# Running the first feed-forward block in pairs of tiles, with five of its expert units inside the scan

## The chip, the cores and the metric

The kernel runs on the 8 cores of one Trainium2 chip. Every core works on its own, without exchanging data: core 2s handles the first 256 tokens of sequence s, core 2s+1 the second 256 with the first 256 as a prefix. The metric is the device time of the slowest core in microseconds (us). The engines of a core are TensorE (PE), VectorE (DVE), ScalarE (ACT), GpSimd (POOL) and SyncE (SP, which issues the DMAs). Each has its own instruction queue and executes it in order; engines wait for each other through semaphores.

## The reference, cut to what matters

Four sub-blocks follow one another, each `x = x + block(layernorm(x))`, on 4 sequences of 512 tokens of width 256:

```python
x = x + mamba(layernorm(x))        # convolution, selective scan with 16 states, out projection
x = x + ffn(layernorm(x))          # the block that this change is about
x = x + ssd(layernorm(x))          # state-space block, 64 heads, in chunks of 32 tokens
x = x + ffn(layernorm(x))

def ffn(x):                        # D = 256, E = 8 experts, the top 2 count
    logits = x @ router_w + router_b
    weights of the two largest by softmax, 0 for the other six
    h = x @ expert_w[e] + expert_b[e]            # all 8 experts, [256, 256] each
    combined = sum_e weight_e * silu(h_e)
    y = x + combined @ proj_w + proj_b
    return norm_w * y / sqrt(mean(y * y) + 1e-6)
```

## The kernel before

The program has two blocks of instructions, with all engines joined between them: `phase_mamba_ffn` (the mamba block and the first feed-forward) and `phase_ssd_ffn` (the rest). In each block every engine's queue is an order written out by hand. 128 tokens are a tile; the 512 tokens of a core are tiles 0 to 3.

**The scan.** The 512 tokens go in two halves of two tiles, and each half takes 16 steps, one per state. A step on DVE is two scan instructions (L1367) and one multiplication that prepares the next step (`inject`, L1356). PE broadcasts the input row of two steps ahead (L1026) and adds up the step two back (`accumulate`, L1036). POOL multiplies the step's states by C (`read_out`, L913), ACT computes the decays (L1212). The buffers between them are rings: three banks of PSUM for the broadcast, six for the decays, four for the states and their products. The last read-out is done by DVE (`read_out_last`, L1386), then DVE gates the half (L1377), PE projects it (`out_proj`, L1060), DVE adds it to x (`add_output`, L1395).

**The feed-forward of a tile.** DVE computes the layernorm statistics (L558 to L565), POOL the reciprocal root (`scales`, L422), DVE normalises to z (L570). PE transposes z (`turn_z`, L446). ACT copies it out twice (`take_zT`, L518 in 16 bits and L519 in 32), DVE computes the 16-bit remainder (`rest_of_z`, L576). PE computes the logits (`router`, L457 and L458), DVE ranks them in a chain of small instructions (`route`, L585 to L611), ACT takes a tanh, DVE makes the gates (`weigh`, L626 and L632). The eight experts go in four units of two (`experts(i, j)`: tile i, unit j): seven matmuls (L479 and L482) into one bank of 512 columns, emptied by a Silu on ACT (L532). DVE adds up six experts with their gates (`combine`, L653 and L656). The last two are mixed in on PE by diagonal matrices that POOL makes (`diagonals`, L429; `mix`, L489 and L496). ACT copies the result (`take_cT`, L539), PE projects it (L507 and L508), DVE adds z (`add_input`, L664), ACT squares (L549), POOL takes the root (`rms`, L437 and L438), DVE scales and adds to x (`finish`, L671 and L674).

**How they overlap.** Tiles 0 and 1 are ready during the second half of the scan. PE runs the units (0,0), (0,1) and (0,2) between the steps 10, 11 and 13, and the other 13 after the scan. Tile by tile the queue after the scan is: `experts(0,3)`, `out_proj(1)`, `experts(1,0)`, `mix(0)`, then units with a turn, a mix, a projection or a router between them. The expert units use two banks for the units 0 to 7 and four banks after that.

**Other work in that stage.** The input weights of the state-space block are split into a high and a low 16-bit part, for two row blocks k: `high_ssd(k)` on ACT (L285) and `low_ssd(k)` on DVE (L290). POOL clears 13 constants of that block (`clear`, L1542; one of them has 4096 columns) and cuts 12 masks (`select`, L1561), in the region of memory that the scan used. DVE derives five small tensors from them (`masks`, L1570 to L1576).

**The start of the second block.** PE: `mix(3)`, `project(3)`, then the transposes for the state-space block. DVE: `finish(2)`, the statistics of tiles 0 to 2, `add_input(3)`, the normalising, `finish(3)`.

Of the kernel before, what the change touches and what calls it, by code (L numbers as in the profile page):

```python
# [9 lines left out]
ALU = mybir.AluOpType  # L10
# [284 lines left out]
class Ffn:  # L295
# [11 lines left out]
    def __init__(self, nc, ctx, groups, x_res, ident, bias, weights, scale, n_few):  # L307
# [31 lines left out]
        self.above = sb("above", [P, E, E])  # L339
        self.equal = sb("equal", [P, E, E])  # L340
        self.rank = sb("rank", [P, 2, E])
        self.picked = sb("picked", [P, E])
        self.mid = sb("mid", [P, 2])
        self.th = sb("th", [P, 2, E])
        self.wt = sb("wt", [P, E])
# [50 lines left out]
    def use_banks(self, turn_bank, mix_banks, out_bank, h_banks):  # L396

        self.turned = turn_bank[:, 0:KD * P]
# [22 lines left out]

    def diagonals(self, pool, i):
# [16 lines left out]
    def turn_z(self, pe, i):  # L442
        nc = self.nc
        pe.wait_ge(self.s_z, i + 1)
        for k in range(KD):
            mm = nc.tensor.transpose(self.turned[:, k * P:(k + 1) * P], self.z[:, i % NT, k * P:(k + 1) * P], self.ident[:])  # L446
        mm.then_inc(self.s_zt, 1)

    def router(self, pe, i):
        nc, q = self.nc, i % 2  # L450
        pe.wait_ge(self.s_zT, i + 1)
        if i == 0:
            pe.wait_ge(self.s_const, 7)
            pe.wait_ge(self.weights.router, 16)
        rps = self.turned[:, 0:self.E]
        for k in range(KD):
            nc.tensor.matmul(rps, self.zT[:, q, k, :], self.weights.w_r[:, k, :], start=(k == 0), stop=False)  # L457
        nc.tensor.matmul(rps, self.ones[:], self.bias.parts[:, self.bias.RB:], start=False, stop=True).then_inc(self.s_r, 1)  # L458

    def ring(self, unit):  # L460
        return 2 if unit < self.n_few else len(self.h_banks)

    def h_bank(self, unit):
        n = self.ring(unit)
        return self.h_banks[len(self.h_banks) - n + unit % n]

    def experts(self, pe, i, j):
# [3 lines left out]
        wait_if(pe, self.s_s, unit - self.ring(unit) + 1)  # L471
# [41 lines left out]
    def take_zT(self, act, i):  # L513
        nc, q = self.nc, i % 2
        act.wait_ge(self.s_zt, i + 1)
        wait_if(act, self.s_h, self.NJ * (i - 1))
        turned = self.turned.rearrange("p (k t) -> p k t", k=KD)
        nc.scalar.activation(self.zh[:, q], turned, ACT.Copy, scale=self.scale.Z_UP)  # L518
        nc.scalar.activation(self.zT[:, q], turned, ACT.Copy).then_inc(self.s_zT, 1)  # L519
# [22 lines left out]
    def square(self, act, i):  # L542
# [5 lines left out]
        wait_if(act, self.s_rr, i - 1)  # L548
        self.nc.scalar.activation(self.sq[:], self.y[:, q, :], ACT.Square, scale=D ** -0.5,  # L549
# [23 lines left out]
    def rest_of_z(self, dve, i):  # L573
        q = i % 2
        dve.wait_ge(self.s_zT, i + 1)
        self.nc.vector.scalar_tensor_tensor(self.zl[:, q], self.zT[:, q], self.scale.Z_UP, self.zh[:, q], ALU.mult,  # L576
                                            ALU.subtract).then_inc(self.s_zl, 1)
# [3 lines left out]
    def take_logits(self, dve, i):  # L581
        dve.wait_ge(self.s_r, i + 1)
        if i == 0:
            dve.wait_ge(self.s_const, 7)
        self.nc.vector.tensor_scalar(self.lg[:, i % 2, :], self.turned[:, 0:self.E], -0.5, None,  # L585
                                     ALU.mult).then_inc(self.s_lg, 1)

    def compare(self, dve, i):
        nc, q, E = self.nc, i % 2, self.E
        other, own = bc_mid(self.lg[:, q, :], E), bc_last(self.lg[:, q, :], E)  # L590
        dve.wait_ge(self.s_lg, i + 1)
        nc.vector.tensor_tensor(self.above[:], other, own, ALU.is_lt)
# [2029 lines left out]
```

## Time and profile before

| | |
|---|---|
| median of 3 runs | 244.84 us (244.38 to 245.25) |
| profiled execution, its own time | 244.76 us |
| its span (slowest core, core 3) | 242.7 us |
| spans of the 8 cores | 241.3 to 242.7 us |
| PE busy over the span | 198.9 us, 82% |
| DVE busy | 183.3 us, 76% |
| ACT busy | 116.2 us, 48% |
| POOL busy | 89.3 us, 37% |

The span goes from the first to the last instruction of the core; the device time has some 2 us around it. Times in rows are microseconds from the span's start. The scan's second half ends at about 115 us, the first block ends at 148.4 us. The busy shares are means over stages with different limits, so the argument rests on the rows of single stages.

### The profile page before, as it was taken

What the parts mean: (1) busy time and instruction counts of PE and PEld (TensorE: products, weight loads), DVE (VectorE), ACT (ScalarE), POOL (GpSimd) and SP (SyncE); (2) the same over time, 40 slices, a digit from 0 to 9 for tenths busy, and PEclk for the clock granted to TensorE, in tenths of its full rate; (3) what the DMA queues carried; (4) which work ended last, traced back from release to release, by engine and by line L of the source; (5) the groups of instructions that cost most, each with busy time, mean ns of one, the idle gap of its engine ahead of it and who ended that gap; (6) DMA issues with size and microseconds to landing.
All of it is one profiled execution on the core that took longest, in us unless ns stands there. A gap on an engine that the chain in (4) does not pass through costs nothing. (4 is left out here: it accounts for less than half of the span.)

```text
span 242.7 us, 3635 instructions; the slowest of 8 cores (241.3 to 242.7 us)
## 1 busy us (share of the span) xinstructions
PE 198.9 (82%) x1222; PEld 131.0 (54%) x1222; DVE 183.3 (76%) x431; ACT 116.2 (48%) x221; POOL 89.3 (37%) x134
## 2 busy tenths in 40 slices
PE   6589999875476596797999997899894999998981
PEld 6468576322122252342566564757693999974640
DVE  2257599999999989999869797748999529376542
ACT  8114699993668213522157532478730124323340
POOL 6134017754446426465784111202397000102111
PEclk9659999999957589999999999999977699999997
DMA  4879384310202030200000000000021210000000
GB/s 109 246 169 297 129 233 135 114 75 16 86 0 86 3 86 1 86 0 0 0 3 0 1 0 3 1 0 3 5 27 18 22 22 0 5 0 0 3 22 22
DMA packets 18588, 12.31 MB, mean 51 GB/s; under 512 B 11910, under 2 KB 17034, under 8 KB 18570
## 3 DMA queue, kind: packets, MB, share of 16 engines
q1 hardware_dynamic: 18570, 12.08, 18.2%
q8 instruction: 10, 0.16, 0.3%
q14 instruction: 8, 0.07, 0.1%
HBM read 11.25 MB, written 0.29 MB: 48 GB/s over the span
## 5 line engine op out<-in xcount | busy, mean ns | idle before, releaser
L913 POOL TENSOR_TENSOR shared_region<-shared_region,m_c_sb 128x512 f32<-128x512 f32 x31 | 39.3, 1266 | 18.6 <-DVE shared_region L1367 18.4
L1036 PE MATMUL m_yps<-shared_region,ident 128*128 128x512 f32 x64 | 37.6, 673 | 5.3 <-DVE m_g L1377 3.5
L1212 ACT ACTIVATE shared_region<-m_delta,m_a_neg 128x256 f32<-128x256 f32 x64 | 27.6, 496 | 13.7 <-DVE shared_region L1367 11.2
L1036 PEld LDWEIGHTS m_yps<-shared_region,ident 128*128 128x128 f32 x64 | 13.6, 218 | 10.4 <-issue 4.9
L1026 PE MATMUL m_Bps<-m_bc,m_sel 96*128 96x512 bf16 x22 | 9.3, 428 | 9.7 <-DVE shared_region L1367 9.7
L656 DVE SCALAR_TENSOR_TENSOR f_acc<-f_s,f_gate,f_acc 128x256 f32<-128x256 f32 x30 | 14.7, 491 | 3.1 <-ACT f_s L532 2.0
L1367 DVE TENSOR_TENSOR_SCAN shared_region<-shared_region,m_carry,m_Bps 128x256 f32<-128x256 f32 x22 | 15.8, 740 | 0.9
L1356 DVE TENSOR_TENSOR m_Bps<-m_u,m_Bps 128x512 f32<-128x512 f32 x22 | 14.9, 677 | 0.0
L1367 DVE TENSOR_TENSOR_SCAN shared_region<-shared_region,m_Bps 128x256 f32<-128x256 f32 x22 | 14.1, 674 | 0.8
L479 PE MATMUL m_front<-f_parts,f_zh 128*128 128x512 f16 x48 | 14.3, 379 | 0.4 <-ACT f_s L532 0.4
L909 POOL COPY m_carry<-shared_region 128x2 f32<-128x2 f32 x16 | 3.0, 185 | 30.1 <-DVE shared_region L1367 30.1
L1026 PEld LDWEIGHTS m_Bps<-m_bc,m_sel 96*128 96x128 bf16 x22 | 2.3, 104 | 20.3 <-DVE shared_region L1367 19.5
L532 ACT ACTIVATE f_s<-m_front,scale_back 128x512 f32<-128x512 f32 x12 | 8.1, 682 | 9.1 <-PE m_front L482 9.1
L1806 POOL TENSOR_TENSOR s_rr<-s_ms,shared_region 128x1 f32<-128x1 f32 x2 | 1.1, 546 | 30.1 <-DVE s_ms L2491 30.1
L2472 DVE SCALAR_TENSOR_TENSOR s_st<-s_st,s_ecs,s_sps 128x64 f32<-128x64 f32 x32 | 6.6, 275 | 6.7 <-PE s_sps L2023 6.6
L1984 PE MATMUL s_dps<-shared_region,s_mst 128*128 128x128 f32 x64 | 10.9, 324 | 0.2 <-DVE s_mst L2406 0.2
L1984 PEld LDWEIGHTS s_dps<-shared_region,s_mst 128*128 128x128 f32 x64 | 9.9, 230 | 1.1 <-DVE s_mst L2406 0.6
L986 PE MATMUL m_front<-m_xc,m_w_conv 128*128 128x256 f32 x32 | 9.5, 460 | 0.9 <-DMA m_conv_b<-in_L_attn_a_conv_b 0.9
L2231 ACT ACTIVATE s_e<-s_dps 128x512 f32<-128x512 f32 x8 | 4.8, 595 | 10.0 <-PE s_dps L1984 10.0
L479 PE MATMUL m_front<-f_parts,f_zl 128*128 128x512 f16 x24 | 9.1, 379 | 0.0
L83 ACT ACT_TABLE_LOAD x7 | 9.0, 1283 | 0.1
L986 PEld LDWEIGHTS m_front<-m_xc,m_w_conv 128*128 128x128 f32 x32 | 7.4, 239 | 2.9 <-ACT m_xc L1179 1.5
(404 smaller groups left out, 509.2 us busy)
## 6 DMA issues: line engine op xcount, KB each, us to landing
m_c_sb<-m_c_rows SPq DMA_DIRECT2D x8, 512.0 KB, 4.2
split_whole<-in_L_ffn_expert_w SPq DMA_DIRECT2D x8, 256.0 KB, 7.5
s_w_in<-in_L_attn_b_W_in SPq DMA_DIRECT2D x2, 656.0 KB, 7.6
m_w_conv<-in_L_attn_a_conv_w SPq DMA_DIRECT2D x1, 1024.0 KB, 9.3
x_res<-in_L_attn_a_x SPq DMA_DIRECT2D x2, 256.0 KB, 7.2
m_w_in<-in_L_attn_a_in_proj_w SPq DMA_DIRECT2D x1, 512.0 KB, 6.7
s_w_out<-in_L_attn_b_W_out SPq DMA_DIRECT2D x1, 512.0 KB, 8.8
shared_region<-s_y SPq DMA_DIRECT2D x32, 16.0 KB, 1.9
```

The costliest lines, as they stand in the source:

```text
L83: self.nc.scalar.activation(self.out[:, self.n:self.n + 1], self.one[:], func)
L479: nc.tensor.matmul(hps, z_part[:, q, k, :], self.weights.parts[:, j, w_part, k, :], start=(k == 0 and z_part is self.zh and w_part == 0), ...
L532: nc.scalar.activation(self.s[:, q, EB * j:EB * (j + 1), :].rearrange("p e n -> p (e n)"), self.h_bank(unit), ACT.Silu, scale=self.scale.b ...
L656: ins = nc.vector.scalar_tensor_tensor(acc, self.s[:, q, e, :], gate, acc, ALU.mult, ALU.add)
L913: nc.gpsimd.tensor_tensor(hc[:, step % NHC], hs[:, step % NHS], bc_mid(c_sb[:, quad % 2, n % NCQ, :], KD), ALU.mult).then_inc(s_hc, 1)
L986: mm = nc.tensor.matmul(bank_of(h, CV)[:, m * TH:(m + 1) * TH], w_conv[:, j, k, m * P:(m + 1) * P], xc[:, k, h * TH + j:h * TH + j + TH], ...
L1026: nc.tensor.matmul(bx[step % len(bx)], sel[:, n, :], bc_mid(bc3[:, h, :], KD), start=True, stop=True).then_inc(s_B, 1)
L1036: nc.tensor.matmul(yps[:].rearrange("p k t -> p (k t)"), ident[:], hc[:, step % NHC].rearrange("p k t -> p (k t)"), start=(n == 0), stop=( ...
L1212: ins = nc.scalar.activation(dA[:, step % NDA, m, :], delta[:, h, m, :], ACT.Exp, scale=a_neg[:, m, n:n + 1])
L1356: nc.vector.tensor_tensor(bank, u[:, h], bank, ALU.mult).then_inc(s_bx, 1)
L1367: ins = nc.vector.tensor_tensor_scan(hs[:, step % NHS, m, :], dA[:, step % NDA, m, :], bx[step % len(bx)][:, m, :], carry[:, n, m:m + 1] i ...
L1984: mm = nc.tensor.matmul(dps[:, j % 2, i, :], mst[:, m, hg * NQ:(hg + 1) * NQ, :].rearrange("p h s -> p (h s)"), tri_c[:].rearrange("p c t ...
```

## The change

- `turn_z`, `router`, `take_zT`, `rest_of_z`, `route` (with all its steps) and `weigh` take a number of tiles n. In the first feed-forward they run for tiles 0 and 1 together, and for 2 and 3 together: the elementwise ones as one instruction of twice the width (except the picking of the two experts, which accumulates per tile), the matmuls one tile after the other with a single hand-over. The transposed tiles have a column range each in the bank, the logits have 8 columns each. In the second feed-forward n is 1 as before.
- Within the scan the normalising moves from step 7 to 6, and the units (0,0), (0,1), (0,2), (0,3), (1,0) stand at the steps 9, 10, 12, 13, 14. After the scan PE goes straight to `out_proj(1)`, and has 11 units left.
- `high_ssd(0)` and `(1)` move to ACT's steps 3 and 4 of the scan. `low_ssd(0)` and `(1)` stand together on DVE, after four experts of tile 1 are added and ahead of `rest_of_z(2, 2)`.
- `clear` is cut in two: ten constants before `scales(1)`, the three others (the wide one among them) once all z are ready, then 6 selections, and the other 6 after `rms(1)`. `masks` moves into the second block, between the statistics of tiles 0 to 2 and `add_input(3)`.
- The bank of an expert unit is awaited by the last unit that used that very bank (`last_in_bank`).

The orders of the queues, where they change:

```diff
 # PE
-            ffn_pieces = {3: lambda: out_proj(0), 5: lambda: accumulate_skip(1), 7: lambda: turn_z(0),
-                          8: lambda: (pe.wait_ge(bias.placed, 96), ffn.router(pe, 0)),
-                          9: lambda: (pe.wait_ge(split.s_step, 4), turn_z(1)),
-                          10: lambda: (experts(0, 0), ffn.router(pe, 1)), 11: lambda: experts(0, 1),
-                          13: lambda: experts(0, 2)}
+            ffn_pieces = {3: lambda: out_proj(0), 5: lambda: accumulate_skip(1), 6: lambda: (pe.wait_ge(split.s_step, 4), turn_pair(0)),
+                          8: lambda: (pe.wait_ge(bias.placed, 96), ffn.router(pe, 0, 2)),
+                          9: lambda: experts(0, 0), 10: lambda: experts(0, 1), 12: lambda: experts(0, 2),
+                          13: lambda: experts(0, 3), 14: lambda: experts(1, 0)}
...
             accumulate(2 * NS - 1)
-            experts(0, 3)
             out_proj(1)
-            experts(1, 0)
+            experts(1, 1)
+            experts(1, 2)
+            experts(1, 3)
+            turn_pair(2)
             mix(0)
-            experts(1, 1)
-            turn_z(2)
             ffn.project(pe, 0)
-            experts(1, 2)
-            ffn.router(pe, 2)
-            experts(1, 3)
+            ffn.router(pe, 2, 2)
             experts(2, 0)
-            turn_z(3)
             mix(1)
             experts(2, 1)
             ffn.project(pe, 1)
-            ffn.router(pe, 3)
             experts(2, 2)
             experts(2, 3)
             experts(3, 0)
+            experts(3, 1)
             mix(2)
-            experts(3, 1)
+            experts(3, 2)
             ffn.project(pe, 2)
-            experts(3, 2)
             experts(3, 3)
 # ACT, from the scan's steps on
-                      7: lambda: ffn.take_zT(act, 0), 10: lambda: ffn.take_zT(act, 1), 12: lambda: (ffn.tanh(act, 0), ffn.silu(act, 0, 0), ffn.silu(act, 0, 1)),
-                      15: lambda: ffn.tanh(act, 1)}
+                      3: lambda: split.high_ssd(act, 0), 4: lambda: split.high_ssd(act, 1),
+                      6: lambda: ffn.take_zT(act, 0, 2), 11: lambda: ffn.silu(act, 0, 0), 12: lambda: ffn.silu(act, 0, 1),
+                      13: lambda: (ffn.tanh(act, 0), ffn.tanh(act, 1), ffn.silu(act, 0, 2)), 14: lambda: ffn.silu(act, 0, 3),
+                      15: lambda: ffn.silu(act, 1, 0)}
...
-            ffn.silu(act, 0, 2)
-            ffn.silu(act, 0, 3)
-            ffn.silu(act, 1, 0)
+            ffn.silu(act, 1, 1)
+            ffn.silu(act, 1, 2)
+            ffn.silu(act, 1, 3)
             ffn.take_cT(act, 0)
-            ffn.silu(act, 1, 1)
-            split.high_ssd(act, 0)
-            ffn.take_zT(act, 2)
-            ffn.silu(act, 1, 2)
+            ffn.take_zT(act, 2, 2)
+            ffn.silu(act, 2, 0)
             ffn.square(act, 0)
             ffn.tanh(act, 2)
-            ffn.silu(act, 1, 3)
-            ffn.silu(act, 2, 0)
-            split.high_ssd(act, 1)
-            ffn.take_zT(act, 3)
+            ffn.tanh(act, 3)
             ffn.take_cT(act, 1)
             ffn.silu(act, 2, 1)
+            ffn.silu(act, 2, 2)
             ffn.square(act, 1)
...
 # DVE after the scan
             read_out_last()
-            ffn.weigh(dve, 1)
             ffn.combine(dve, 0, stop=2)
             gate(1)
             ffn.combine(dve, 0, start=2)
             add_output(1)
             ffn.statistics(dve, 1)
+            ffn.combine(dve, 1, stop=1)
             ffn.normalise(dve, 2)
             ffn.normalise(dve, 3)
-            ffn.combine(dve, 1, stop=4)
-            ffn.rest_of_z(dve, 2)
+            ffn.combine(dve, 1, start=1, stop=4)
+            split.low_ssd(dve, 0)
+            split.low_ssd(dve, 1)
+            ffn.rest_of_z(dve, 2, 2)
+            ffn.combine(dve, 1, start=4)
             ffn.add_input(dve, 0)
-            ffn.route(dve, 2)
-            ffn.combine(dve, 1, start=4)
-            ffn.weigh(dve, 2)
+            ffn.route(dve, 2, 2)
             ffn.finish(dve, 0)
-            split.low_ssd(dve, 0)
-            ffn.rest_of_z(dve, 3)
+            ffn.weigh(dve, 2, 2)
+            ffn.combine(dve, 2, stop=2)
             ffn.add_input(dve, 1)
-            ffn.route(dve, 3)
-            ffn.combine(dve, 2)
-            ffn.weigh(dve, 3)
+            ffn.combine(dve, 2, start=2, stop=4)
             ffn.finish(dve, 1)
-            split.low_ssd(dve, 1)
-            const.masks(dve)
+            ffn.combine(dve, 2, start=4)
+            ffn.combine(dve, 3, stop=4)
             ffn.add_input(dve, 2)
-            ffn.combine(dve, 3)
+            ffn.combine(dve, 3, start=4)
 # POOL after the scan
-            const.clear(pool)
+            const.clear_first(pool)
             ffn.scales(pool, 1)
-            const.select(pool)
+            pool.wait_ge(ffn.s_z, 4)
+            const.clear_rest(pool)
+            const.select(pool, 0, 6)
             ffn.rms(pool, 0)
             ffn.diagonals(pool, 2)
+            ffn.diagonals(pool, 3)
             ffn.rms(pool, 1)
-            ffn.diagonals(pool, 3)
+            const.select(pool, 6, 12)
             ffn.rms(pool, 2)
```

## Rows read from the trace of the kernel before

**Rows 1.** Busy time by stretch: us, each engine's busy us (instructions), granted PE clock, DMA.
```profile
110.00:117.00 7.00, 5.20 (x15) 1.88 (x14) 6.68 (x19) 1.11 (x3) 3.78 (x4) 1.00 0.00 0
117.00:148.00 31.00, 30.20 (x165) 18.11 (x163) 25.31 (x69) 15.38 (x30) 14.24 (x35) 1.00 0.00 1
```

**Rows 2.** PE's instructions in order of time: start, us, engine, line, tiles, shapes.
```profile
98.51 1.02 PE L1036 MATMUL m_yps<-shared_region,ident 128*128 128x512 f32 x2
...
117.01 0.59 PE L479 MATMUL m_front<-f_parts,f_zh 128*128 128x512 f16 x2
...
118.53 1.89 PE L1060 MATMUL m_Bps<-m_w_out,m_g 128*128 128x256 f32 x8
...
121.77 0.61 PE L489 MATMUL m_mix_bank<-ident,f_acc 128*128 128x128 f32 x4
...
123.10 0.59 PE L479 MATMUL m_front<-f_parts,f_zh 128*128 128x512 f16 x2
...
124.84 1.03 PE L507 MATMUL m_mix_bank<-f_w_p,f_cT 128*128 128x256 f32 x4
...
125.82 0.60 PE L479 MATMUL m_front<-f_parts,f_zh 128*128 128x512 f16 x2
...
127.38 0.61 PE L457 MATMUL m_turn_bank<-f_w_r,f_zT 128*128 128x8 f32 x4
...
140.32 0.68 PE L489 MATMUL m_mix_bank<-ident,f_acc 128*128 128x128 f32 x4 [0.21 <-DVE f_acc L656]
...
147.04 0.38 PE L482 MATMUL m_front<-bias_parts,scale_bias_up 96*128 96x512 bf16 x1
```

**Rows 3.** The same view of ACT, at the end of the first block and just behind.
```profile
147.46 0.69 ACT L532 ACTIVATE f_s<-m_front,scale_back 128x512 f32<-128x512 f32 x1 [0.83 <-PE m_front L482]
150.22 0.38 ACT L539 ACTIVATE f_cT<-s_dps 128x256 f32<-128x256 f32 x1 [2.07 <-PE s_dps L496]
```

**Rows 4.** The same view of DVE, in the scan.
```profile
96.84 1.39 DVE L1367 TENSOR_TENSOR_SCAN shared_region<-shared_region,m_carry,m_Bps 128x256 f32<-128x256 f32 x2
...
98.91 0.75 DVE L1367 TENSOR_TENSOR_SCAN shared_region<-shared_region,m_carry,m_Bps 128x256 f32<-128x256 f32 x1
...
102.04 0.20 DVE L592 TENSOR_TENSOR f_above<-f_lg 128x64 f32<-128x64 f32 x1
102.16 0.22 DVE L593 TENSOR_TENSOR f_equal<-f_lg 128x64 f32<-128x64 f32 x1
...
115.30 0.69 DVE L1386 TENSOR_TENSOR shared_region<-shared_region,m_c_sb 128x512 f32<-128x512 f32 x1
```

**Rows 5.** The same view of DVE, behind the scan.
```profile
117.22 0.68 DVE L1377 TENSOR_TENSOR m_g<-m_yps,m_sz 128x512 f32<-128x512 f32 x1
...
120.52 0.69 DVE L1395 TENSOR_TENSOR x_res<-x_res,m_Bps 128x512 f32<-128x512 f32 x1 [0.60 <-PE m_Bps L1060]
...
123.46 0.75 DVE L570 TENSOR_SCALAR f_z<-x_res,f_mv,f_rstd 128x256 f32<-128x256 f32 x2 [0.82 <-POOL f_rstd L422]
...
132.35 1.57 DVE L290 SCALAR_TENSOR_TENSOR s_w_in_parts<-s_w_in,split_up,s_w_in_parts 128x1312 f16<-128x1312 f32 x1
...
143.11 0.28 DVE L1570 TENSOR_TENSOR shared_region<-shared_region,ident 128x128 f32<-128x128 f32 x1
...
144.00 0.18 DVE L1576 TENSOR_SCALAR shared_region<-s_a_exp 128x64 f32<-128x64 f32 x1
...
151.93 0.42 DVE L664 TENSOR_TENSOR f_y<-s_mps,f_z 128x256 f32<-128x256 f32 x1 [0.86 <-PE s_mps L508]
```

**Rows 6.** The same view of POOL, and of DVE beside it.
```profile
119.11 3.51 POOL L1542 MEMSET shared_region<- 128x4096 f32 x1
119.44 0.48 DVE L656 SCALAR_TENSOR_TENSOR f_acc<-f_s,f_gate,f_acc 128x256 f32<-128x256 f32 x1
...
129.41 0.57 POOL L438 TENSOR_TENSOR f_rr<-f_ms,f_half 128x1 f32<-128x1 f32 x1
...
131.71 0.72 DVE L674 TENSOR_TENSOR x_res<-x_res,f_o 128x256 f32<-128x256 f32 x1
```

More of the change, by code:

```diff
@@ L454, in router, with bank_no, last_in_bank @@
             pe.wait_ge(self.weights.router, 16)
[L455 to L461, printed above, removed]
+        for q in range(i % 2, i % 2 + n):
+            rps = self.logits[:, q, :]
+            for k in range(KD):
+                nc.tensor.matmul(rps, self.zT[:, q, k, :], self.weights.w_r[:, k, :], start=(k == 0), stop=False)
+            mm = nc.tensor.matmul(rps, self.ones[:], self.bias.parts[:, self.bias.RB:], start=False, stop=True)
+        mm.then_inc(self.s_r, n)
+    def bank_no(self, unit):
+        n = 2 if unit < self.n_few else len(self.h_banks)
+        return len(self.h_banks) - n + unit % n
     def h_bank(self, unit):
-        n = self.ring(unit)
-        return self.h_banks[len(self.h_banks) - n + unit % n]
+        return self.h_banks[self.bank_no(unit)]
+    def last_in_bank(self, unit):
+        return max((u for u in range(unit) if self.bank_no(u) == self.bank_no(unit)), default=-1)
     def experts(self, pe, i, j):
@@ L470, in experts @@
         unit = self.NJ * i + j
-        wait_if(pe, self.s_s, unit - self.ring(unit) + 1)
+        wait_if(pe, self.s_s, self.last_in_bank(unit) + 1)
         if j == 0:
@@ L583, in take_logits @@
+    def take_logits(self, dve, i, n=1):
+        at = self.together(i, n)
+        dve.wait_ge(self.s_r, i + n)
         if i == 0:
             dve.wait_ge(self.s_const, 7)
[L585 to L592, printed above, removed]
-        self.routing(dve).mark(nc.vector.tensor_tensor(self.equal[:], other, own, ALU.is_equal))
@@ L635, in weigh, with route @@
-    def weigh(self, dve, i):
-        self.softmax(dve, i)
-        self.drop_rest(dve, i)
+        for q in range(i % 2, i % 2 + n):
+            self.nc.vector.scalar_tensor_tensor(self.picked[:, q], self.rank[:, q, :], 2.0, self.lg[:, q, :], ALU.is_lt,
+                                                ALU.mult, accum_out=self.mid[:, q:q + 1]).then_inc(self.s_mid, 1)
+    def route(self, dve, i, n=1):
+        self.take_logits(dve, i, n)
+        self.compare(dve, i, n)
+        self.find_ties(dve, i, n)
+        self.add_ties(dve, i, n)
+        self.rank_logits(dve, i, n)
+        self.pick_two(dve, i, n)
@@ new lines, in softmax, with drop_rest @@
+    def softmax(self, dve, i, n=1):
+        at = self.together(i, n)
+        dve.wait_ge(self.s_th, i + n)
+        self.routing(dve).mark(self.nc.vector.tensor_scalar(self.wt[:, at], self.th[:, at], 0.5, 0.5, ALU.mult, ALU.add))
+    def drop_rest(self, dve, i, n=1):
+        at = self.together(i, n)
+        wait_if(dve, self.s_diag, i + n - 2)
+        self.routing(dve).wait()
+        self.nc.vector.scalar_tensor_tensor(self.gate[:, at], self.rank[:, at], 2.0, self.wt[:, at], ALU.is_lt,
+                                            ALU.mult).then_inc(self.s_gate, n)
@@ L1558, in select @@
                 (self.rep, ALU.is_ge, 0, [[1, DI]], -HP, 0.0),
-                (self.rep, ALU.is_ge, HP - 1, [[-1, DI]], HP, 0.0)):
+                (self.rep, ALU.is_ge, HP - 1, [[-1, DI]], HP, 0.0))
+        for tile_, op, base, pattern, channel, fill in selections[first:last]:
             pool.wait_ge(self.s_const, self.done)
```

146 lines of the change are left out of this document (72 added, 74 removed).

## The prediction, made before the changed kernel ran

> **What bounds the kernel now.** I read the busy time by stretch first, then the timelines of PE, DVE, ACT and POOL around the changed stage. Two stretches matter. In the scan DVE is the bound: 6.68 of 7.00 us busy from 110 to 117, PE 5.20 [rows 1]. Behind it PE is: 30.20 of 31.00 us busy from 117 to 148 at full clock, DVE 25.31, ACT 15.38, POOL 14.24 [rows 1]. The first block ends when PE's last unit has been emptied: its matmul ends at 147.04 + 0.38 = 147.42 [rows 2], the Silu runs from 147.46 to 148.15 [rows 3]. After it all engines go on from one common point, so what the first block gains or loses there is passed on whole, unless the second block's start changes too.
>
> The reader is to see in rows 2 that PE's starts follow one another without a hole, so that slots can be read from them: `experts(0,3)` 118.53 - 117.01 = 1.52; `out_proj(1)` and a unit up to 121.77, so 1.72 for `out_proj`; a mix 123.10 - 121.77 = 1.33; a unit and a turn up to 124.84, so 0.22 for a turn; a projection 125.82 - 124.84 = 0.98; a router about 0.5 (0.61 for its first matmuls, less the overlap with what follows). Check on the kernel before: 13 units 19.76, `out_proj` 1.72, two turns 0.44, three mixes 3.99, three projections 2.94, two routers 1.0: 29.85. From 117.01 that ends at 146.86, and the last matmul runs 0.17 past its slot (0.38 less a seventh of 1.52): 147.03. Measured 147.42, so 0.4 us are stalls, nearly all of them at `mix(2)`, which waits for `combine(2)` at 140.32 [rows 2].
>
> **Part 1: the scan.** DVE sets its end. Pairing merges eight small instructions (logits, two comparisons, two tie steps, rank, softmax, gates). One of 64 columns takes a slot of 0.12 us [rows 4]; of 128 columns, between the same 0.12 and 0.24. So pairing saves between 0 and 8 x 0.12 = 0.96; I take 0.05 each, 0.4 us, the half that is per instruction and not per column. The paired remainder of z, 512 columns, should take the 0.69 of another 512-column instruction [rows 4] for two of 0.4: 0.02 to 0.1. Together the scan ends 0.45 us earlier (bounds 0 and 1.1): `read_out_last` starts at 114.85 for 115.30.
>
> PE has to fit five units between the steps. A DVE step takes 98.91 - 96.84 = 2.07 us [rows 4]; of it PE uses 0.22 for the broadcast and 0.86 for the accumulate (1.02 less its tail [rows 2]), which leaves 1 us and the time of DVE's inserts; a unit takes 1.52. Going through the steps with these slots: z is ready at about 93.5, the transposes end at 94.3, ACT's two copies at 95.6, the routers and the remainder of z at 98.3. Unit (0,0) starts at 99.95, (0,1) at 102.55, (0,2) at 107.0, (0,3) at 109.6, (1,0) at 112.0 and ends at 113.55. Each bank is free by then: Silu (0,0) has from 101.6 to 107.0, with its table load, and Silu (0,2) starts at 108.7 behind both tanhs and is needed at 112.0. Then come accumulate 29 and 30, to 115.3, and the last can start at 115.6, when `read_out_last` has ended. So the units cost the scan nothing, with a margin of 0.3 us. If that cover goes, up to 1.52 of the last unit shows.
>
> **Part 2: the start of PE's stretch.** The gate, started by the last accumulate, moves from 117.22 [rows 5] to 116.77, and with its 0.68 `out_proj(1)` starts at 117.48. Before, `experts(0,3)` stood in front and it began at 118.53 [rows 2]. `add_output` starts 120.52 - 118.53 = 1.99 behind it [rows 2, 5]: at 119.47, 1.05 earlier. POOL's ten narrow memsets are over by then, where the wide one ran to 122.62 [rows 6] and held the root up by a tenth or two. The z of tiles 2 and 3, at 123.46 to 124.21 before [rows 5], are ready by 123.0.
>
> **Part 3: PE's stretch.** From 117.48: `out_proj` 1.72, 11 units 16.72, the turns 0.44, three mixes 3.99, three projections 2.94, routers 1.0: 26.81, to 144.29, and 0.17 to the end. Two stalls are new. `project(0)` now follows `mix(0)` at once, without a unit between them. The mix ends at 125.7, its copy takes 0.38 [rows 3], and the projection starts at 126.15, not at 125.53: 0.62. Behind that copy ACT makes the two paired copies of zT, 1.1 to 1.2 us for 2 x 512 columns (a 512-column Silu takes 0.69 [rows 3]), to 127.22; the router would start at 127.13 and starts at 127.27: 0.14. `experts(2,0)` at 128.25 needs the remainder of z. DVE's queue: z to 122.93, three experts of tile 1 to 124.5, the two low parts of 1.57 [rows 5], 0.08 of it overlapping, to 127.5, the remainder to 128.2. Just in time. The last matmul ends at 144.29 + 0.17 + 0.76 = 145.2, against 147.42: 2.2 us earlier. In one line: the start 0.47 later, two units fewer 3.04, stalls 0.36 more.
>
> What is late next. `mix(1)` at 129.77 needs `add_input(0)`, done at 129.55. `project(1)` at 132.6 needs a copy that is queued behind two tanhs, which wait for the paired route (131.5): 132.4. `mix(2)` at 139.68 needs `combine(2)`, whose last two experts stand behind `finish(1)`, which waits for POOL's root, which waits for a square queued behind Silu (2,2): unit (2,2) ends at 135.3, Silu 136.0, square 136.5, POOL's two steps 0.85 (the second is 0.57 [rows 6]) 137.4, finish 0.95 and two experts 1.05: 139.4. Three margins of 0.2 to 0.3. POOL's second six selections run beside the last of these; I add 0.15 for it.
>
> **Part 4: the start of the second block.** `masks` costs 144.00 - 143.11 and 0.1 for its last, 1.0 [rows 5], from 150.99 to 151.99. DVE was idle there for 0.86, up to `add_input(3)` at 151.93 [rows 5], so that comes 0.1 later (bounds 0 and 0.2), and the chain through square, root and statistics passes it on. The rest of the second block has the same instructions, at other columns of one bank. The high parts on ACT move into gaps of over 1.5 us in the scan: nothing; if a gap failed, DVE would still have four decays in store.
>
> **Sum.** -2.2 + 0.15 + 0.1 = -1.95. The profiled execution took 244.76 us (span 242.7), the median of the runs is 244.84, 0.08 above it. From the median: 242.9 us.
>
> **A rule that speaks against it.** While POOL's diagonals ran, adding a tile to x took 0.72 [rows 6], where an addition of the same size takes 0.42 [rows 5]. Beside the memset of 3.51 us an expert's addition took its usual 0.48 [rows 6]. The Trainium skill (GPSIMD Engine Reference, section Specifications) says that POOL shares its SBUF interfaces with VectorE, and that VectorE instructions with two SBUF inputs contend with it. The low parts have two SBUF inputs, and the change puts them beside that memset. By this rule, taken whatever POOL's instruction is, they would wait for it, and the time would be rival A's.
>
> **Rivals.**
> A, slower: the low parts wait for the memset. POOL starts the second clearing at 123.0; two narrow ones of 0.7 and then 3.51 [rows 6] end at 127.2. The low parts would start then, not at 124.5, the remainder of z would be 2.7 late, PE would have no unit left to run, and `experts(2,0)` starts 2.7 later: 242.9 + 2.7 = 245.6. It turns the sign from a delay of 1.95 us on. For it: the 0.72 beside POOL. Against it: the 0.48 beside this very memset [rows 6].
> B: the units do not fit in the scan; a late Silu or a ring that backs up uses the margin of 0.3 and pushes the last accumulate behind a unit. Three quarters of 1.52 show: 244.0. For it: three units in three steps at the end. Against it: PE was idle for 1.8 of the last 7 us [rows 1].
> C: the chain through `finish(1)` bounds `mix(2)`, its head a microsecond later than I follow it, or PE waits as much at `project(1)`: 243.9. For it: margins of 0.2. Against it: DVE has 25.31 us of work in 31 [rows 1], and less after the change.
> D, more gain: pairing saves the full 1.1 in the scan: 242.3.
>
> **How the numbers follow.** A measurement of this kernel can tell 0.3%, 0.73 us, from no change. The forecast with its own spread (242.4 to 243.5) has 0.64, D 0.06, B 0.11, C 0.11, A 0.05, and 0.03 remain for what I don't see on the slow side, such as a lower granted clock behind PE's new gaps. Faster by over 0.3% (under 244.1): the forecast, D, and nearly half of B and C: 0.80. Within: the rest of B and C: 0.13. Slower: A and the remainder: 0.07. The range of 242.0 to 244.2 takes in B, C and D with the bounds of the scan's saving and of the masks, and leaves A out.
>
> **What would show it right or wrong.** Right: `out_proj(1)` follows the gate directly, near 117.5; from there to the end of PE's last unit it is 27.7 us, with holes of 0.6 and 0.15 around `project(0)`; `add_input(3)` comes 0.1 later within its block, which else keeps its length. A would be an L290 longer than 1.57 or a hole before `experts(2,0)`; B, DVE idle in the last steps or the last accumulate behind 115.7; C, a hole before `mix(2)` released by `combine(2)`. The forecast is wrong if the first block does not end 2 us earlier, or the second is longer by more than 0.2.

## The result, and the profile after

The changed kernel takes 243.02 us (median of 7 runs) for 244.91 before in the same comparison. In one of the seven, of 259.54 us, the cores of one die had a lower granted clock; the other six took 241.26 to 243.51, median 242.51, and the ratio goes by them. Ratio 0.9893, 95% interval 0.9855 to 0.9932: faster by 1.7 to 3.6 us by the interval, by 1.9 us by the median of all seven and by 2.4 by that of the six. 242.9 was predicted. In a second comparison it took 243.71 for 246.12 before, ratio 0.9903 (0.9867 to 0.9939).

The profiled execution took 243.02 us, its slowest core is core 7 with 241.0 us. Its rows stand 0.65 us later than those of core 3 before, because everything up to the first half's `add_output` took that much longer there (88.68 for 88.03). Of the change only the two high parts on ACT fall in that part, and `add_output(0)` waits for PE's projection and not for them. Lines of `kernel.py` have moved: L1378 is the scan, L1056 the accumulate, L1080 `out_proj`, L491 and L494 the units, L501 and L508 a mix, L519 a projection, L465 a router, L674 an expert's addition.

PE's timeline in the changed kernel, from the last accumulate on:

```profile
114.19 1.88 PE L1056 MATMUL m_yps<-shared_region,ident 128*128 128x512 f32 x4
116.38 1.12 PE L1056 MATMUL m_yps<-shared_region,ident 128*128 128x512 f32 x2 [0.31 <-DVE shared_region L1397]
118.29 1.99 PE L1080 MATMUL m_Bps<-m_w_out,m_g 128*128 128x256 f32 x8 [0.78 <-DVE m_g L1388]
...
125.55 1.06 PE L508 MATMUL m_mix_bank<-f_diag,f_s 128*128 128x128 f32 x8
127.08 1.13 PE L519 MATMUL m_mix_bank<-f_w_p,f_cT 128*128 128x256 f32 x4 [0.47 <-ACT f_cT L550]
...
128.16 0.51 PE L465 MATMUL m_turn_bank<-f_w_r,f_zT 128*128 128x8 f32 x4
...
129.28 0.59 PE L491 MATMUL m_spare<-f_parts,f_zh 128*128 128x512 f16 x2
...
140.69 0.61 PE L501 MATMUL m_mix_bank<-ident,f_acc 128*128 128x128 f32 x4
...
145.82 0.38 PE L494 MATMUL m_front<-bias_parts,scale_bias_up 96*128 96x512 bf16 x1
147.38 0.68 PE L501 MATMUL s_dps<-ident,f_acc 128*128 128x128 f32 x4 [1.18 <-PEq L712]
```

The rows show this: accumulates 29 and 30 end just ahead of the last one, which waits only for DVE; `out_proj(1)` follows the gate with nothing between; one hole of 0.6 in front of `project(0)`, around the copy (by the slots; the view's idle time of 0.47 counts from the modelled end of the mix); a small one in front of 129.28; none at `mix(2)` (140.69), which before waited [rows 2]. The stretch lasts from 118.29 to 146.20: 27.91 us, predicted 27.7.

The windows of the same core, to be read beside [rows 1] (same columns):

```profile
110.00:117.00 7.00, 6.69 (x24) 2.70 (x21) 6.75 (x13) 1.49 (x3) 4.02 (x5) 1.00 0.00 0
118.29:146.20 27.91, 27.32 (x150) 17.12 (x150) 22.09 (x53) 10.68 (x23) 13.59 (x29) 1.00 0.00 1
```

PE's idle time in the last 7 us of the scan, 1.8 us before, is now 0.3: it is filled with units. DVE's rows at the joints:

```profile
98.17 0.67 DVE L588 SCALAR_TENSOR_TENSOR f_zl<-f_zT,f_zh 128x512 f16<-128x512 f32 x1
...
115.39 0.93 DVE L1397 TENSOR_TENSOR shared_region<-shared_region,m_c_sb 128x512 f32<-128x512 f32 x1
117.54 0.69 DVE L1388 TENSOR_TENSOR m_g<-m_yps,m_sz 128x512 f32<-128x512 f32 x1 [0.44 <-PE m_yps L1056]
...
125.37 3.08 DVE L290 SCALAR_TENSOR_TENSOR s_w_in_parts<-s_w_in,split_up,s_w_in_parts 128x1312 f16<-128x1312 f32 x2
128.36 0.78 DVE L588 SCALAR_TENSOR_TENSOR f_zl<-f_zT,f_zh 128x512 f16<-128x512 f32 x1
...
134.48 0.75 DVE L671 TENSOR_SCALAR f_acc<-f_s,f_gate 128x256 f32<-128x256 f32 x1
135.27 0.71 DVE L674 SCALAR_TENSOR_TENSOR f_acc<-f_s,f_gate,f_acc 128x256 f32<-128x256 f32 x1
```

and POOL's beside them:

```profile
114.59 1.18 POOL L434 TENSOR_TENSOR f_diag<-ident,f_gate 128x256 f32<-128x256 f32 x2
...
124.01 4.22 POOL L1553 MEMSET shared_region<- 64x512 f32 x3 [0.83 <-DVE f_z L582]
128.31 2.71 POOL L1573 TENSOR_SCALAR_AFFINE_SELECT shared_region<-shared_region 128x128 f32<-128x128 f32 x6
...
134.47 1.23 POOL L434 TENSOR_TENSOR f_diag<-ident,f_gate 128x256 f32<-128x256 f32 x2 [1.45 <-DVE f_gate L650]
```

`read_out_last` started earlier as forecast but took 0.93 for 0.69 [rows 4], beside the diagonals. The change put them exactly there, which its description above does not list: before, those of tile 0 were made between POOL's read-outs 13 and 14 and those of tile 1 at 116.36, behind `read_out_last`; now both stand behind POOL's last read-out. The two low parts ran beside the memset at full speed: 3.08 us for two with a slot of 1.5, so rival A is out. The remainder of z took 0.78 beside the selections, 0.67 in the scan. The kernel before had already shown that, in rows that the forecast did not use (POOL's selections and DVE's remainder of one tile, which takes 0.40 to 0.42 elsewhere):

```profile
123.39 5.28 POOL L1561 TENSOR_SCALAR_AFFINE_SELECT shared_region<-shared_region 128x128 f32<-128x128 f32 x12
127.36 0.82 DVE L576 SCALAR_TENSOR_TENSOR f_zl<-f_zT,f_zh 128x256 f16<-128x256 f32 x1 [0.82 <-ACT f_zT L519]
```

**Where the time went, core by core.** A single execution's slowest core mixes three things, which the first and last starts of a line tell apart on every core. "Stage" is from the start of `add_output(0)` to the start of the last unit's last matmul.

| | before, 8 cores | changed, 8 cores |
|---|---|---|
| start of `add_output(0)` | 86.5 to 88.0 | 84.3 to 88.7 |
| stage | 59.0 | 57.0 to 57.4 |
| last unit to first state update | 38.0 to 38.4 | 38.2 to 38.3 |
| first to last state update | 19.2 to 19.5 | 18.4 on five cores, 18.8, 18.9, 19.5 |
| last state update to last addition to x | 35.6 | 35.5 to 35.6 |

(A state update is the instruction by which DVE carries the state of the state-space block from one chunk to the next, 32 of them on a core.) The stage is the change: 1.9 us less on seven cores, 1.6 on the eighth. Another 1.0 on the median core comes from a part of the second block in which nothing was changed. The start scatters, and the slowest core is mostly one with a late start: 88.0 before, 88.7 here.

### The profile page after: what moved, and what is told of

Same layout as the page of the kernel before. It is cut to its first block and busy times, and to the rows that moved or that the text cites. A ratio compares the mean times of both kernels' runs of the same rounds, so it can differ in the third digit from the quotient of the medians.

```text
span 241.0 us, 3613 instructions; the slowest of 8 cores (236.9 to 241.0 us)
## 1 busy us (share of the span) xinstructions
PE 199.1 (83%) x1222; PEld 130.7 (54%) x1222; DVE 181.2 (75%) x413; ACT 115.8 (48%) x217; POOL 90.0 (37%) x134
## 5 line engine op out<-in xcount | busy, mean ns | idle before, releaser
L1056 PE MATMUL m_yps<-shared_region,ident 128*128 128x512 f32 x64 | 38.8, 694 | 3.9 <-DVE m_g L1388 3.5
L1056 PEld LDWEIGHTS m_yps<-shared_region,ident 128*128 128x128 f32 x64 | 14.0, 222 | 8.5 <-issue 5.0
L674 DVE SCALAR_TENSOR_TENSOR f_acc<-f_s,f_gate,f_acc 128x256 f32<-128x256 f32 x30 | 15.0, 501 | 2.5 <-ACT f_s L543 1.5
L1378 DVE TENSOR_TENSOR_SCAN shared_region<-shared_region,m_carry,m_Bps 128x256 f32<-128x256 f32 x22 | 15.8, 740 | 0.9
L1378 DVE TENSOR_TENSOR_SCAN shared_region<-shared_region,m_Bps 128x256 f32<-128x256 f32 x22 | 14.1, 674 | 0.8
L491 PE MATMUL m_front<-f_parts,f_zh 128*128 128x512 f16 x48 | 14.3, 379 | 0.0
L1046 PEld LDWEIGHTS m_Bps<-m_bc,m_sel 96*128 96x128 bf16 x22 | 2.3, 104 | 19.3 <-DVE shared_region L1378 18.4
L1006 PE MATMUL m_front<-m_xc,m_w_conv 128*128 128x256 f32 x32 | 10.3, 492 | 1.8 <-DMA m_conv_b<-in_L_attn_a_conv_b 1.8
L1006 PEld LDWEIGHTS m_front<-m_xc,m_w_conv 128*128 128x128 f32 x32 | 8.0, 257 | 4.1 <-issue 2.5
L1996 PE MATMUL s_dps<-shared_region,s_mst 128*128 128x128 f32 x64 | 9.8, 301 | 0.2 <-DVE s_mst L2418 0.2
L1996 PEld LDWEIGHTS s_dps<-shared_region,s_mst 128*128 128x128 f32 x64 | 8.9, 209 | 1.1 <-DVE s_mst L2418 0.6
L491 PE MATMUL m_front<-f_parts,f_zl 128*128 128x512 f16 x24 | 9.1, 379 | 0.0
L2035 PE MATMUL s_sps<-s_bm,s_xw 128*128 128x256 f32 x16 | 5.2, 457 | 4.7 <-DVE s_st L2484 4.7
```

The source lines that it names most:

```text
L491: nc.tensor.matmul(hps, z_part[:, q, k, :], self.weights.parts[:, j, w_part, k, :], start=(k == 0 and z_part is self.zh and w_part == 0), ...
L674: ins = nc.vector.scalar_tensor_tensor(acc, self.s[:, q, e, :], gate, acc, ALU.mult, ALU.add)
L1006: mm = nc.tensor.matmul(bank_of(h, CV)[:, m * TH:(m + 1) * TH], w_conv[:, j, k, m * P:(m + 1) * P], xc[:, k, h * TH + j:h * TH + j + TH], ...
L1046: nc.tensor.matmul(bx[step % len(bx)], sel[:, n, :], bc_mid(bc3[:, h, :], KD), start=True, stop=True).then_inc(s_B, 1)
L1056: nc.tensor.matmul(yps[:].rearrange("p k t -> p (k t)"), ident[:], hc[:, step % NHC].rearrange("p k t -> p (k t)"), start=(n == 0), stop=( ...
L1378: ins = nc.vector.tensor_tensor_scan(hs[:, step % NHS, m, :], dA[:, step % NDA, m, :], bx[step % len(bx)][:, m, :], carry[:, n, m:m + 1] i ...
```

## The experiments

The stage and the length of the state updates (medians of the 8 cores in the profiled execution) separate effects of 0.2 us that the times cannot. The kernel before was timed again in each comparison, and its median moved from 244.91 to 246.12, so a time is to be read beside that of the kernel before in its own row. Where no ratio stands, each of the two is a single run, but for the last row's kernel before (11 runs).

| kernel | stage | state updates | us | before, same comparison | ratio to before |
|---|---|---|---|---|---|
| before | 59.0 | 19.4 | 244.91 | 244.91 | |
| changed | 57.1 | 18.4 | 243.02 | 244.91 | 0.9893 (0.9855 to 0.9932) |
| changed, again | 57.1 | 18.4 | 243.71 | 246.12 | 0.9903 (0.9867 to 0.9939) |
| one unit out | 58.4 | 19.5 | 244.62 | 246.12 | 0.9951 (0.9929 to 0.9973) |
| two units out | 60.7 | 18.4 | 246.24 | 246.12 | 1.0015 (0.9987 to 1.0043) |
| diagonals early | 56.9 | 18.6 | 242.62 | 245.34 | |
| routers first | 57.0 | 18.4 | 242.08 | 245.34 | |
| both of these | 56.7 | 18.8 | 242.36 | 246.12 | 0.9876 (0.9836 to 0.9916) |
| both, DVE reordered | 56.2 | 18.7 | 242.18 | 245.26 | 0.9857 (0.9808 to 0.9906) |
| before with a fourth unit | 58.6 | 19.6 | 244.81 | 245.34 | |
| masks back | 57.1 | 18.4 | 243.33 | 245.34 | |
| first block lengthened | 57.1 | 19.3 | 245.07 | 245.26 | |

**The changed kernel again.** Unchanged code.

> The changed kernel once more, beside the others. Stage 57.1 to 57.2 on the cores; the start of the stage (84 to 89 us) varies from core to core. If the fall of the granted clock near 30 us behind the last unit depends only on when that stretch falls, some cores will have it and some not, as in the first profile (1 of 8 had it; 8 of 8 before the change).

Stage 57.0 to 57.1 on all cores; starts 85.1 to 88.5. The state updates took 18.4 on seven cores and 18.8 on one.

**One unit out of the scan.**

```diff
-                          13: lambda: experts(0, 3), 14: lambda: experts(1, 0)}
+                          13: lambda: experts(0, 3)}
...
             out_proj(1)
+            experts(1, 0)
             experts(1, 1)
```

> The changed kernel with unit (1,0) taken out of the scan and put behind out_proj(1). Theory (units in the scan are free, PE bounds the stretch behind it): stage 1.5 us longer than the changed kernel, 58.7, the last accumulate where it was. Rival (five units crowd the scan, the end of the scan waits for PE): the last accumulate comes earlier, and the stage is longer by clearly less than 1.5.

The gate stood 28.8 to 28.9 us behind `add_output(0)`, as in the changed kernel: the fifth unit costs the scan nothing, and rival B is out. The stage grew by 1.25 and not 1.5, as the hole in front of `experts(2,0)` was gone: PE came a unit later and z's remainder was there. The time contains more than the unit: the state updates, whose instructions are the same, took 19.5 to 19.7 on five cores here and 18.2 to 18.4 on three.

**Two units out.**

```diff
-                          9: lambda: experts(0, 0), 10: lambda: experts(0, 1), 12: lambda: experts(0, 2),
-                          13: lambda: experts(0, 3), 14: lambda: experts(1, 0)}
+                          9: lambda: experts(0, 0), 10: lambda: experts(0, 1), 12: lambda: experts(0, 2),
+                          }
...
             out_proj(1)
+            experts(0, 3)
+            experts(1, 0)
             experts(1, 1)
```

> The changed kernel with the units (0,3) and (1,0) taken out of the scan and put behind out_proj(1); the pairing, the split of the clearing and the masks stay. Theory: stage 60.2, 3.0 longer than the changed kernel and 1.2 longer than the kernel before, since (0,3) then no longer stands in the shadow of the gate. Rival (the gain is in the pairing and the moves of the small work, not in the units): stage near 57.5 and a time within 0.5 us of the changed kernel.

The time is that of the kernel before, but two things cancel in it: the stage is 0.9 to 1.8 longer than before, and the state updates are 1.0 shorter. So in the stage pairing, split clearing and moved masks gain nothing without the units, and the rival is out. The stage was 59.9 on three cores (2.8 more than the changed kernel, 3.0 expected) and 60.7 to 60.9 on the other five. Windows of core 0 of this kernel:

```profile
108.00:112.00 4.00, 2.05 (x4) 0.39 (x3) 3.82 (x8) 0.00 (x0) 2.50 (x3) 1.00 0.00 0
112.00:116.00 4.00, 3.76 (x4) 0.80 (x4) 2.55 (x6) 0.00 (x0) 1.20 (x4) 0.57 0.00 0
```

and of core 0 of the changed kernel:

```profile
108.00:112.00 4.00, 4.00 (x17) 1.74 (x16) 3.82 (x9) 0.74 (x2) 2.25 (x3) 1.00 0.00 0
112.00:116.00 4.00, 3.13 (x8) 0.96 (x6) 3.50 (x6) 0.69 (x1) 2.15 (x8) 1.00 0.00 0
```

Without the two units PE was busy for 2.05 of 4 us, and then the granted clock fell: 0.57 on the mean from 112 to 116, most of it at the lower level of 1.2 GHz. The last accumulates took up to twice their time, and the gate came 0.8 to 1.0 later on five cores; on the three others the clock stayed at 1.00. In both profiles of the changed kernel the clock was 1.00 from 112 to 117 on all 8 cores, where PE was busy for 3.9 of the 5 us or more. So the two units also keep the clock up at the end of the scan. It is not their number alone: the kernel before has three units in the scan as this one has, each a step later, and its clock was 1.00 there on all 8 cores [rows 1].

**The fourth unit without the pairing.** In the kernel before:

```diff
-                          13: lambda: experts(0, 2)}
+                          13: lambda: experts(0, 2), 14: lambda: experts(0, 3)}
...
-            experts(0, 3)
             out_proj(1)
...
-                      15: lambda: ffn.tanh(act, 1)}
+                      15: lambda: (ffn.silu(act, 0, 2), ffn.tanh(act, 1))}
...
-            ffn.silu(act, 0, 2)
             ffn.silu(act, 0, 3)
```

> The kernel before with unit (0,3) moved into step 14 of the scan, nothing paired. The unit stood in front of out_proj(1), beside the wait for the gate. Theory: PE's stretch loses 1.52 but has to wait for the gate, so out_proj(1) starts 0.6 earlier and the stage is 58.4, 0.6 less than before (59.0). Rival (the scan has no room for a fourth unit without the pairing): DVE waits in the last steps, and the stage is not shorter.

0.45 of the 0.6 came, and the rival is out: the gate stood where it was. `out_proj(1)` started 0.57 earlier and then took 1.99 for 1.89. A unit of 1.52 us brought so little because two thirds of it had stood in the shadow of the gate: PE waits there now, `out_proj` with 0.78 us idle in front of it. The unit behind it was worth 1.25 in the experiment above.

The same run shows what the wide clearing does. First its POOL and DVE, then the kernel before, where POOL's clearing ended at 122.62:

```profile
117.50 5.32 POOL L1540 MEMSET shared_region<- 128x8 f32 x13 [0.28 <-PE m_yps L1036]
122.06 0.79 DVE L565 TENSOR_SCALAR f_ve<-f_mv 128x2 f32<-128x2 f32 x1
...
122.32 0.33 DVE L565 TENSOR_SCALAR f_ve<-f_mv 128x2 f32<-128x2 f32 x1
```

This step of the statistics, two columns wide, takes 0.17 in the changed kernel, with no clearing beside it. Beside the memset it ended 0.02 to 0.04 us after it on all 8 cores of both kernels, however early it had started. So with the clearing in one piece the z of tiles 2 and 3 were ready 36.2 us behind `add_output(0)` in both kernels, though `out_proj(1)` came earlier here; in the changed kernel, where `out_proj(1)` starts another 0.3 earlier, it was 35.3. The forecast's tenth or two is what the clearing cost at its old place; once `out_proj(1)` starts earlier, it costs 0.6.

**The diagonals earlier.**

```diff
                 if n == 4:
                     ffn.scales(pool, 0)
-            ffn.diagonals(pool, 0)
-            ffn.diagonals(pool, 1)
+                if n == 13:
+                    ffn.diagonals(pool, 0)
+                    ffn.diagonals(pool, 1)
```

> The changed kernel with the diagonals of tiles 0 and 1 made between POOL's read-outs 13 and 14 of the second half. In the changed kernel they run beside DVE's read_out_last, which takes 0.93 us for its 0.69. Theory (two engines at one memory interface): read_out_last 0.69 again, the last accumulate and all behind it 0.24 earlier, stage 56.9 to 57.0. Rival (POOL's last read-out becomes late by the 1.2 us of the diagonals and takes the place of the wait): last accumulate as late as before or later.

```profile
113.01 1.18 POOL L434 TENSOR_TENSOR f_diag<-ident,f_gate 128x256 f32<-128x256 f32 x2 [0.30 <-DVE f_gate L650]
115.69 0.69 DVE L1398 TENSOR_TENSOR shared_region<-shared_region,m_c_sb 128x512 f32<-128x512 f32 x1
```

As expected: 0.69 again, the gate at 28.6 behind `add_output(0)` for 28.9, the stage 0.24 to 0.34 shorter on seven cores. The eighth, with the longest stage (57.4), had its gate at 29.1.

**The routers first.**

```diff
 # PE
             mix(0)
-            ffn.project(pe, 0)
             ffn.router(pe, 2, 2)
+            ffn.project(pe, 0)
 # ACT
-            ffn.take_cT(act, 0)
             ffn.take_zT(act, 2, 2)
+            ffn.take_cT(act, 0)
 # DVE
             split.low_ssd(dve, 0)
-            split.low_ssd(dve, 1)
             ffn.rest_of_z(dve, 2, 2)
...
             ffn.route(dve, 2, 2)
+            split.low_ssd(dve, 1)
             ffn.finish(dve, 0)
```

> The changed kernel with only the reordering: routers of tiles 2 and 3 ahead of project(0), ACT's two copies of zT ahead of the copy of the mix, the second low part behind route(2,2). Theory: the hole of 0.64 in front of project(0) and that of 0.24 in front of experts(2,0) go, stage 56.3. Rival: finish(0) and all behind it on DVE come 0.9 later, and PE waits at mix(2) or project(1) for it: stage 57.0.

The rival held. Its core 5, DVE, POOL and PE:

```profile
130.54 1.58 DVE L290 SCALAR_TENSOR_TENSOR s_w_in_parts<-s_w_in,split_up,s_w_in_parts 128x1312 f16<-128x1312 f32 x1
130.79 1.37 POOL L442 TENSOR_TENSOR f_ms<-f_ss,f_rms_eps 128x1 f32<-128x1 f32 x1 [0.93 <-ACT f_sq L561]
132.83 0.48 DVE L689 SCALAR_TENSOR_TENSOR f_o<-f_y,f_rr,f_norm_w 128x256 f32<-128x256 f32 x1 [0.72 <-POOL f_rr L443]
...
139.75 0.68 PE L501 MATMUL m_mix_bank<-ident,f_acc 128*128 128x128 f32 x4 [0.27 <-DVE f_acc L674]
```

Both holes at the routers went, worth 0.65 by `experts(2,0)`, and 0.4 came back as a new wait at `mix(2)`. POOL's addition of one column, 0.22 us long in the changed kernel, took 1.37 beside the low part, which itself took its usual 1.58: here DVE held POOL up. So `finish(0)` and all of DVE behind it came late.

**Both together.** The same two edits in one kernel.

> The changed kernel, with the diagonals of tiles 0 and 1 made before POOL's last read-out, the routers of tiles 2 and 3 ahead of project(0) (and ACT's copy of zT ahead of the copy of the mix), and the second low part behind route(2,2). Stage = from add_output(0) on DVE to the start of the last matmul of unit (3,3); 59.0 us before, 57.1 to 57.2 in the changed kernel on nearly every core. My theory (PE bounds this stretch, and what is left in it are three holes: 0.24 from read_out_last slowed by POOL's diagonals, 0.64 at project(0), 0.24 at experts(2,0)): stage 56.0 to 56.3, some 1 us less than the changed kernel, median near 242.0. Rival (DVE is the true bound behind PE, the work moved only shifts the wait to mix(1), project(1) or mix(2)): stage 57.0 or more, no gain.

Stage 56.7 on all cores: the gains add up (0.24 and 0.18 make the 0.40), and the part of the theory that put it at 56.0 to 56.3 failed at `mix(2)`.

**Both, with DVE reordered.**

```diff
             ffn.route(dve, 2, 2)
-            split.low_ssd(dve, 1)
             ffn.finish(dve, 0)
...
-            ffn.finish(dve, 1)
             ffn.combine(dve, 2, start=4)
+            ffn.finish(dve, 1)
             ffn.combine(dve, 3, stop=4)
+            split.low_ssd(dve, 1)
```

> The changed kernel with early diagonals and the routers first (as the run of both), but the second low part moved on into DVE's idle time in front of add_input(2), and finish(1) behind the last experts of combine(2). In the run of both PE waited at mix(2) for combine(2), which stood behind finish(1), delayed by POOL's root beside the low part. Theory: that wait goes and PE's stretch has no hole left behind the gate: stage 56.4, for 56.8 of both and 57.1 of the changed kernel; median 0.6 to 0.9 us below the changed kernel. Rival (PE's gain is bounded elsewhere, at mix(1) or project(1)): 56.8 again.

Stage 56.2 on all 8 cores, 0.9 less than the changed kernel and 2.8 less than before. Its stage was forecast at 56.4. Its median of 242.18 is 1.5 below that of the changed kernel's second comparison, but the two were not timed against each other, and the intervals of their ratios overlap: what is measured surely is the stage. Of PE's instructions from 112 us to the end of the first block only `out_proj(1)` has an idle time in front of it that the view shows (the second row is the start of the next block):

```profile
117.65 1.99 PE L1081 MATMUL m_Bps<-m_w_out,m_g 128*128 128x256 f32 x8 [0.78 <-DVE m_g L1389]
146.07 0.68 PE L501 MATMUL s_dps<-ident,f_acc 128*128 128x128 f32 x4 [1.19 <-PEq L712]
```

**The masks back in the first block.**

```diff
             ffn.combine(dve, 3, stop=4)
+            const.masks(dve)
             ffn.add_input(dve, 2)
...
             statistics(range(EARLY))
-            const.masks(dve)
```

> The changed kernel with the five mask instructions back at the end of DVE's queue in the first block. Theory: both places are covered, in the first block by DVE's idle time of 1.9 us before add_input(2), in the second all but 0.05 to 0.1 us by its wait for project(3): stage 57.1 to 57.2 as in the changed kernel, and from the start of the second block to add_input(3) 3.48 us for 3.53.

Stage 57.1, state updates 18.4, and 3.48 us to `add_input(3)` on five cores, as expected: the masks cost 0.05 us at most in either place, and it was not they that shortened the state updates.

**The first block lengthened.**

```diff
             experts(3, 3)
+            pe.wait_ge(ffn.s_lg, 4)
+            keep_busy(nc, turn_bank[:, 0:P], ident, 12)
```

> The changed kernel with 12 idle matmuls of PE added at the end of the first block, on a bank that nothing reads; they lengthen that block by about 1.95 us, so that the second starts as late behind the scan as in the kernel before. From the first to the last update of the states: 19.2 to 19.5 us on all cores before, 18.4 on most cores of the changed kernel, whose second block has the same work. Theory (the granted clock's fall near 30 us behind the last unit depends on when that stretch comes): on most cores the fall is back and it is 19.2 or more. Rival (the masks or something else that moved in the second block took the fall away): 18.4 stays.

The theory held in what it says of the time: 19.2 to 19.5 on seven cores. Where it looked for the cause it was off: the fall near 30 us behind the last unit came back on all 8 cores, but from the last unit to the first state update it is 40.2 us, and less the 1.95 that were added the 38.2 of the changed kernel, which has this fall on one core of 8. And on three cores of the kernel with one unit out the state updates took 19.6 to 19.7 without it. What lengthens the state updates is the next fall, behind PE's idle time at their start. Core 3 of the three kernels, two windows of 4 us from its first state update on (the clock is the third number from the end). Before:

```profile
185.00:189.00 4.00, 2.30 (x7) 1.93 (x8) 2.84 (x11) 0.00 (x0) 1.49 (x2) 0.57 0.13 15
189.00:193.00 4.00, 4.00 (x30) 3.88 (x30) 3.15 (x11) 1.09 (x2) 0.00 (x0) 0.57 0.22 24
```

changed:

```profile
182.20:186.20 4.00, 2.34 (x9) 2.11 (x10) 3.44 (x15) 0.00 (x0) 1.46 (x2) 0.79 0.15 18
186.20:190.20 4.00, 4.00 (x81) 3.88 (x79) 2.72 (x8) 1.08 (x2) 0.00 (x0) 0.79 0.22 25
```

lengthened:

```profile
184.00:188.00 4.00, 2.33 (x7) 1.97 (x8) 2.86 (x12) 0.00 (x0) 1.47 (x2) 0.53 0.12 15
188.00:192.00 4.00, 4.00 (x39) 3.88 (x39) 3.15 (x11) 1.08 (x2) 0.00 (x0) 0.62 0.25 27
```

PE does the same matmuls in all three; in the changed kernel it gets through 81 of them in the second window, in the others through 30 and 39. Over all cores of the twelve profiles, the mean granted clock of the first 10 us of the state updates and their length go together: 0.66 or 0.67 with 19.1 to 19.7 us, 0.68 to 0.71 with 18.7 to 19.1, 0.83 with 18.1 to 18.4, and 1.00, on one core of the lengthened kernel, with 16.7. The 12 matmuls are work for PE as well as a delay, and no run delays the second block without any.

## Why the prediction was right

The sign and the main terms came as forecast; several steps missed by small amounts, and a saving outside of the changed part was not seen. That the median came within 0.1 us of the forecast is luck. The part that was worked out gave 1.82 of its 1.95 us: the first block 1.87 for 2.05, the masks 0.05 for 0.1. The state updates added 1.0 on most cores, and the scatter of the starts took a part back. By the six runs named above the gain is 2.4.

- **The start of PE's stretch.** Forecast from the gate, at 117.48 in the time of core 3; measured 118.29 - 0.65 = 117.64. Pairing saved more than taken: `read_out_last` at 115.39 - 0.65 = 114.74, for 114.85 (0.56 earlier than before; the 1.1 of rival D did not come). The step that missed is the one for POOL: I followed its read-outs and memsets, and not that the diagonals, moved behind the read-outs, then run beside `read_out_last`, a cost that the forecast put at nothing. That cost 0.24, shown by moving them back.
- **The units in the scan.** Forecast free, with 0.3 us to spare. Measured: accumulate 30 ends 0.3 before the last can start, and with a unit less the gate stood in the same place, so rival B is out.
- **PE's stretch.** 27.7 forecast, 27.91 measured. `project(0)`: a hole of 0.62 forecast, 0.64 measured (127.08 less the 0.89 of the mix's second part from 125.55). The router: 0.14 forecast, none measured. `experts(2,0)`: "just in time" forecast, 0.24 late. The z of tiles 2 and 3 were ready at 123.95 - 0.65 = 123.30 for 122.93, as the start, `out_proj` (2.10 to the addition for 1.99) and the statistics were a tenth or more later each; and the remainder, behind both low parts, was slowed by the selections to 0.78 for 0.69. On the one core where it took 0.69 the stage was 0.1 shorter. `mix(2)`: a margin of 0.3, with 0.15 set aside, forecast; the additions ended 0.45 before the mix, so the 0.15 was not spent. Rival C did not come, though its mechanism did as soon as PE was made faster in the experiments.
- **The masks.** From the start of the second block to `add_input(3)`: 151.93 - 148.45 = 3.48 before, 150.76 - 147.23 = 3.53 after. 0.05 for the 0.1 forecast.
- **The second block's length.** "The same instructions" was taken to mean the same time. The state updates took 1.0 us less on most cores (18.4 for 19.4), since the granted clock behind PE's idle time was higher there. This missed term has the same sign as the gain. The spans of the slowest cores hide it in part, by the late start of core 7 (0.65) and its second block, only 0.4 shorter: 0.65 - 1.87 (first block from there on) - 0.4 is -1.6, as between the spans of 242.7 and 241.0. The median core's span fell by 2.8, from 241.6 to 238.8.
- **Rival A.** Two low parts in 3.08 us beside the memset. The Trainium skill (GPSIMD Engine Reference, section Specifications) names VectorE instructions with two SBUF inputs among those that contend with POOL. By that rule the trace agrees for POOL's two-input instructions (0.71 for 0.48, 0.93 for 0.69) and not for its memset.

What stays open: why the start of the stage scatters from 84.3 to 89.7 us over cores and kernels. The kernel before with a fourth unit scatters too (85.3 to 88.2), so it is not the pairing. The granted clock goes with it in part: over the twelve profiles, the 29 cores whose clock was at its upper level for more than 8 of the first 18 us start at 84.3 to 86.6, the other 67 at 85.4 to 89.7. No run here isolates it. Open as well: what decides which clock the state updates get.

## What to carry to other kernels

When the engine that bounds a stage is idle in the stage in front of it, move whole pieces of its work there, and count each by what it stood behind: the piece beside a wait brought 0.45 us of its 1.5, the next one 1.25. Before a small instruction of DVE or POOL is moved, look what the other of the two runs at the new place: a two-input one beside a two-input one cost 0.24 here, and a small step of DVE beside a wide memset waited for the memset's end. And measure a change of 1% by the length of its stage on every core, where it is sharp to 0.1 us, since the slowest core's time carries a scatter of two.

## What the runs showed of the hardware

The same instructions, at another time, got another granted clock. The state updates had a mean clock of 0.66 in their first 10 us on 8 of 8 cores before and 0.83 or 0.70 on 7 of 8 after, and 0.66 again on 7 of 8 when 1.95 us of idle matmuls were added to the block in front: 0.5 to 1.3 us of time that belongs to no instruction of the change, and with the one core that kept 1.00, 2.6 us. Later is not worse in itself: with one unit out, 1.25 us later, it was 0.66 on five cores; with two out, 2.8 to 3.7 us later, 0.70 or 0.83 on all 8. A gain of 1% measured in one kernel can contain as much.

DVE and POOL held each other up, in both directions. DVE's two-input instruction took 0.93 for 0.69 and 0.71 for 0.48 beside POOL's diagonals, an instruction of DVE with one tensor and a scalar for each row took 0.75 for 0.35 there, and POOL's addition of one column took 1.37 for 0.22 beside DVE's low part of 1.58. A memset of POOL did not hold up DVE's two-input instructions (0.48, and 3.08 for two low parts). It did hold up one with a single input: 0.33 and 0.79 for 0.17, up to the memset's end.
